# Neighbour sums of a four-part graph network: fp32 products replaced by two float32r products, edge counts in 28 streams, node types packed

**Profiler page.** How to read it: one execution, slowest core, us unless ns; L and a number is a source line. 1 busy time by engine, 2 the same in 40 slices (tenths; PEclk the granted TensorE clock), 3 DMA queues, 4 the chain that set the end, 5 groups by cost and what they waited for, 6 DMA issues and landing times. The chain is left out here.

```text
span 3668.8 us, 41632 instructions
## 1 busy us (share of the span) xinstructions
PE 2547.9 (69%) x11549; PEld 1685.0 (46%) x11549; DVE 1784.8 (49%) x4219; ACT 1086.6 (30%) x2892; POOL 2168.6 (59%) x1938
## 2 busy tenths in 40 slices
PE   1557993666664567993666675536958888868997
PEld 1325662555553335662555563324434444434454
DVE  6543442565554455442565564432028878861102
ACT  0113441222222443441222222431024555540001
POOL 4276556777778777556777778762027777750000
PEclk9975555777777875555777877867979999978998
DMA  9999996888985658996888996565726666637773
GB/s 337 315 362 317 395 393 189 241 264 264 265 252 140 141 116 290 394 392 202 252 262 259 274 264 146 109 164 163 290 74 188 186 184 189 189 96 271 259 252 134
DMA packets 679360, 869.13 MB, mean 237 GB/s; under 512 B 138146, under 2 KB 562153, under 8 KB 639605
## 3 DMA queue, kind: packets, MB, share of 16 engines
q1 hardware_dynamic: 321380, 577.32, 45.3%
q0 software_dynamic: 118784, 157.05, 19.0%
q10 hardware_dynamic: 239008, 132.59, 12.2%
HBM read 438.44 MB, written 428.35 MB: 236 GB/s over the span
## 5 line engine op out<-in xcount | busy, mean ns | idle before, releaser
L1688 POOL DMA_INDIRECT att_rows<-table,kvrow x784 | 796.4, 1016 | 247.5 <-issue 234.0
L1456 POOL DMA_INDIRECT matrix<-count,place x392 | 618.7, 1578 | 286.1 <-DMA matrix<-count,place 198.4
L2215 POOL DMA_INDIRECT msg_rows<-rows,msg_src x392 | 405.3, 1034 | 327.0 <-DMA msg_src<-in_src_pt 207.8
L1538 DVE COPY tab_part<-tab_bank 128x512 f32<-128x512 f32 x400 | 257.4, 686 | 306.5 <-DMA table<-tab_part 277.6
L1746 PE MATMUL att_po<-att_message,att_mate 128*128 128x264 f32 (+1 forms) x1568 | 392.1, 405 | 10.7 <-ACT att_out L1814 4.9
L1579 PE MATMUL tab_bank<-wk,tab_kv 32*128 32x256 f32 x1600 | 363.7, 695 | 26.2 <-DVE tab_part L1538 18.2
L1715 PE MATMUL att_pq<-a,att_mate 128*128 128x128 f32 x1152 | 218.4, 350 | 225.7 <-DVE att_prod L1872 225.6
L1872 DVE TENSOR_TENSOR att_prod<-att_rows,att_pq 128x512 f32<-128x512 f32 x196 | 134.6, 687 | 423.7 <-DMA att_rows<-table,kvrow 423.3
L1746 PEld LDWEIGHTS att_po<-att_message,att_mate 128*128 128x128 f32 x1568 | 303.7, 236 | 64.3 <-DVE att_message L1923 25.8
L1579 PE MATMUL tab_bank<-wv,tab_kv 32*128 32x256 f32 x1600 | 332.4, 617 | 0.0
L1715 PEld LDWEIGHTS att_pq<-a,att_mate 128*128 128x128 f32 x1152 | 198.4, 256 | 253.5 <-issue 249.5
(11 more groups left out here) (405 smaller groups left out, 4223.4 us busy)
## 6 DMA issues: line engine op xcount, KB each, us to landing
table<-tab_part SPq DMA_DIRECT2D x200, 1024.0 KB
gcn_cells<-matrix SPq DMA_DIRECT2D x50, 1568.0 KB
att_sums<-att_out ACTq DMA_DIRECT2D x196, 272.0 KB
nb_cells<-matrix SPq DMA_DIRECT2D x25, 1568.0 KB
a<-query_rows SPq DMA_DIRECT2D x144, 256.0 KB
query_rows<-a SPq DMA_DIRECT2D x16, 1568.0 KB
att_message<-in_ea_rows SPq DMA_DIRECT2D x98, 256.0 KB, 4.0
sums<-att_out ACTq DMA_DIRECT2D x98, 256.0 KB, 6.0
```

What stands on the lines that cost most here:

```text
L1456: nc.gpsimd.indirect_dma_start(D.matrix, bass.IndirectOffsetOnAxis(ap=K.place[:, col:col + 1], axis=0), K.count[:, col:col + 1], None, com ...
L1538: nc.vector.tensor_copy(quad_columns(c // 2, c % 2), bank[c // 2 % 2 * 4 + c % 2][:, :].rearrange("p (n r d) -> p n r d", n=2, d=QUAD)).th ...
L1688: nc.gpsimd.indirect_dma_start(rows[g % RR][:, j, :], None, D.table, bass.IndirectOffsetOnAxis(ap=K.kvrow[:, t:t + 1], axis=0)).then_inc(r ...
L2215: nc.gpsimd.indirect_dma_start(rows[g % RR][:, j, :], None, D.rows, bass.IndirectOffsetOnAxis(ap=src[:, t:t + 1], axis=0)).then_inc(rows_i ...
```

**Timings so far.**

| | us |
|---|---|
| median of 3 runs | 3678.27 (3674.94 to 3678.37) |
| profiled execution, its own time | 3670.51 |
| its span | 3668.8 |
| TensorE busy | 2547.9 (69%) |
| GpSimd busy | 2168.6 (59%) |
| VectorE busy | 1784.8 (49%) |
| ScalarE busy | 1086.6 (30%) |

**Reference program.**

```python
x = _layernorm(x + _L0_gnn_ref(x, ...))   # typed attention, two layers, 16 node types
x = _layernorm(x + _L1_gnn_ref(x, ...))   # neigh = segment_sum(x_comb[src], dst); relu((x_comb + neigh) @ W1 + b1) @ W2 + b2
x = _layernorm(x + _L2_gnn_ref(x, ...))   # messages of edges
x = _layernorm(x + _L3_gnn_ref(x, ...))   # two graph convolutions:

def _gcn_conv(x, W, b, src, dst, edge_norm, num_nodes):
    h = x @ W
    msg = h[src] * edge_norm[:, None]
    agg = jax.ops.segment_sum(msg, dst, num_segments=num_nodes)
    return agg + b
```

**Modification.** The node rows are split before each sum: ScalarE copies them into a float32r tensor (the high part), VectorE subtracts it from the fp32 row (the low part, also float32r). The count matrix is read as float32r. Each block of columns gets two products, one with the high and one with the low rows. The edges are dealt to 28 streams of 14 tiles instead of 8 of 49; a row of the matrix grows from 3,136 to 3,168 numbers, and the adds wait per block of four streams. The number of adds stays 392, but they are shared out over the stages anew. The types of four node tiles are packed into one integer, so that TensorE loads one register for four tiles instead of four.

```diff
-STREAMS = 8
-TURNS = TILES // STREAMS
+STREAMS, BLOCK, SEEK = 28, 4, 8
+TURNS, BLOCKS = TILES // STREAMS, STREAMS // BLOCK
-COUNTS = {"qkv0": range(0, 4), "tab0": range(4, 18), "att0": range(18, 21), "upd0": range(21, 25),
-          "qkv1": range(25, 28), "tab1": range(28, 42), "att1": range(42, 45), "upd1": range(45, TURNS)}
+COUNTS = {"qkv0": range(0, 24), "tab0": range(24, 152), "att0": range(152, 176), "upd0": range(176, 196),
+          "qkv1": range(196, 220), "tab1": range(220, 348), "att1": range(348, 372), "upd1": range(372, TILES)}
-AW = -(-(EXT + STREAMS) // 64) * 64
+AW = -(-(EXT + STREAMS) // 32) * 32
...
+def tile_kinds(nc, K, k):
+    packed = nc.tensor.value_load(K.kinds[0:1, k:k + 1], min_val=0, max_val=NTYPES ** J - 1)
+    return [(packed >> (4 * j)) & (NTYPES - 1) for j in range(J)]
...
+def count_tiles(nc, K, D, pool, tiles, added):
+    for n, col in enumerate(tiles):
+        b = n // BLOCK
+        if n % BLOCK == 0 and b >= BLOCKS:
+            pool.wait_ge(added[b % BLOCKS], 16 * BLOCK * (b // BLOCKS))
         nc.gpsimd.indirect_dma_start(D.matrix, bass.IndirectOffsetOnAxis(ap=K.place[:, col:col + 1], axis=0),
-                                     K.count[:, col:col + 1], None, compute_op=ALU.add).then_inc(added[k], 16)
+                                     K.count[:, col:col + 1], None, compute_op=ALU.add).then_inc(added[b % BLOCKS], 16)
... graph_layers (adjacency alike)
-                return nc.tensor.matmul(acc[c][:, 0:m], rows[:, i, :], cells[(l * NT + i) % R][:, part(c)], start=i == 0, stop=False)
+                return nc.tensor.matmul(acc[c][:, 0:m], own[:, i, :], counts[(l * NT + i) % R][:, even(c)],
+                                        start=i == 0 and own is highs[l], stop=False)
...
-                    for c in range(n):
-                        last = add(l, i, rows, c)
+                    for own in (highs[l], lows[l]):
+                        for c in range(n):
+                            last = add(l, i, own, c)
                     last.then_inc(used, 1)
... ScalarE
+            for k in range(steps):
+                nc.scalar.activation(highs[0][:, tiles(k), :], first[:, tiles(k), :], ACT.Copy).then_inc(topped, 1)
... VectorE
+            def halve(l, k, rows):
+                dve.wait_ge(topped, l * steps + k + 1)
+                nc.vector.tensor_tensor(lows[l][:, tiles(k), :], rows[:, tiles(k), :], highs[l][:, tiles(k), :].bitcast(F32), ALU.subtract).then_inc(halved, 1)
+            for k in range(steps):
+                halve(0, k, first)
```

More of the change, by code:

```diff
@@ L4 @@
 import concourse.mybir as mybir
-F32, I32, BF16, U8 = mybir.dt.float32, mybir.dt.int32, mybir.dt.bfloat16, mybir.dt.uint8
+F32, I32, BF16, U8, F32R = mybir.dt.float32, mybir.dt.int32, mybir.dt.bfloat16, mybir.dt.uint8, mybir.dt.float32r
 ALU = mybir.AluOpType
@@ L128, in constants @@
         pid = s.sb("pid", [P, 1], I32)
-        spare = s.sb("spare", [P, STREAMS], I32)
+        spare = s.sb("spare", [P, STREAMS + SEEK], I32)
         head, tile, part = s.sb("head", [P, P], I32), s.sb("tile", [P, HS], I32), s.sb("part", [P, 1], I32)
@@ L402, in _ @@
             link(nc.vector.tensor_scalar(kind_f[:, :], kind[:, 0:SLOTS], NTYPES - 1.0, None, ALU.min))
-            link(nc.vector.tensor_copy(K.tile_type[:, :], kind_f[:, :]))
+            by_four = kind_f[:, :].rearrange("p (k j) -> p j k", j=J)
+            link(nc.vector.tensor_copy(kinds_f[:, :], by_four[:, J - 1, :]))
+            for j in range(J - 2, -1, -1):
+                link(nc.vector.scalar_tensor_tensor(kinds_f[:, :], kinds_f[:, :], float(NTYPES), by_four[:, j, :], ALU.mult, ALU.add))
+            link(nc.vector.tensor_copy(K.kinds[:, :], kinds_f[:, :]))
             link(nc.vector.tensor_scalar(of_type[:, :], kind_f[0:NTYPES, :], K.pid[0:NTYPES, 0:1], None, ALU.is_equal))
@@ L466, in search_space @@
     S.equal = [s.sb(f"equal{u}", [P, P]) for u in range(2)]
-    S.found, S.again, S.away = (s.sb(x, [P, STREAMS]) for x in ("found", "again", "away"))
+    S.found, S.again, S.away = (s.sb(x, [P, SEEK]) for x in ("found", "again", "away"))
     return S
 def lay_cells(nc, K, pe, S, i, turn):
-    half = STREAMS // 2
+    half = SEEK // 2
     for h in range(2):
@@ L477, in lay_cells @@
         for j in range(half):
-            col = turn * STREAMS + h * half + j
+            col = turn * SEEK + h * half + j
             last = nc.tensor.transpose(S.seek[h][:, j * P:(j + 1) * P], K.cell[:, col:col + 1].broadcast_to([P, P]), K.ident[:, :])
@@ L483, in search @@
 def search(nc, K, dve, S, i, turn):
-    half = STREAMS // 2
-    for k in range(STREAMS):
-        col = turn * STREAMS + k
+    half = SEEK // 2
+    for k in range(SEEK):
+        col = turn * SEEK + k
         if k % half == 0:
@@ L530, in project @@
         flipped, kept = s.sem("flipped"), s.sem("kept")
-        added = [s.sem(f"added{k}") for k in range(STREAMS)]
+        added = [s.sem(f"added{k}") for k in range(BLOCKS)]
         turn = [s.sb(f"turn{u}", [P, W]) for u in range(2)]
@@ L574, in _ @@
                                              bass.IndirectOffsetOnAxis(ap=K.slot[:, t:t + 1], axis=0)).then_inc(fetched[t // J], 16)
-            if len(turns):
-                for k in range(STREAMS):
-                    pool.wait_ge(added[k], 16 * len(turns))
+            await_tiles(pool, turns, added)
         @block.tensor
@@ L591, in _ @@
                 pe.wait_ge(copied, k + 1)
+                kinds = tile_kinds(nc, K, k)
                 for j in range(J):
-                    kind = nc.tensor.value_load(K.tile_type[0:1, k * J + j:k * J + j + 1], min_val=0, max_val=NTYPES - 1)
                     if k >= 1:
@@ L596, in _ @@
                     nc.tensor.matmul(acc[j][:, 0:M], turn[k % 2][:, j * P:(j + 1) * P],
-                                     w[:, bass.ds(kind, 1), :].rearrange("p t o -> p (t o)"), start=True, stop=True).then_inc(mapped, 1)
+                                     w[:, bass.ds(kinds[j], 1), :].rearrange("p t o -> p (t o)"), start=True, stop=True).then_inc(mapped, 1)
                 lay_cells(nc, K, pe, S, k, seeks[k])
@@ L681, in update @@
         feat_in = s.sem("feat_in")
-        turned_in = [s.sem(f"turned_in{k}") for k in range(STREAMS)]
+        turned_in = [s.sem(f"turned_in{k}") for k in range(BLOCKS)]
         hid_out = [s.sem(f"hid_out{v}") for v in range(4)]
@@ L743, in _ @@
                                                  bass.IndirectOffsetOnAxis(ap=K.end_slot[:, t:t + 1], axis=0)).then_inc(fetched[k], 16)
-            count_turns(nc, K, D, pool, turns, turned_in)
-            for k in range(STREAMS):
-                pool.wait_ge(turned_in[k], 16 * len(turns))
+            count_tiles(nc, K, D, pool, turns, turned_in)
+            await_tiles(pool, turns, turned_in)
         @block.tensor
@@ L771, in _ @@
             for k in range(n):
-                kinds = [nc.tensor.value_load(K.tile_type[0:1, k * J + j:k * J + j + 1], min_val=0, max_val=NTYPES - 1)
-                         for j in range(J)]
+                kinds = tile_kinds(nc, K, k)
                 if k + 1 < n:
@@ L1312, in _, with adjacency @@
                 keep(n - 1)
-def adjacency(nc, K, D, tag, rows, out, onehot, relu_bias=None, prepare=None, residual=None, residual_bias=None):
+def adjacency(nc, K, D, tag, rows, out, spare, low_part, relu_bias=None, prepare=None, residual=None, residual_bias=None):
     R = 4
@@ L1323, in adjacency @@
         cells = [s.sb(f"cells{r}", [P, AW]) for r in range(R)]
-        ids = s.sb("ids", [STREAMS, N], I32)
-        ends, span = s.sb("ends", [P, STREAMS]), s.sb("span", [STREAMS, P])
+        ids = spare[0:STREAMS, 0:N + N % 2].bitcast(I32)
+        ends = s.sb("ends", [P, STREAMS])
+        high, low = s.sb("high", [P, NT, P], F32R), low_part[:, :].rearrange("p (t d) -> p t d", d=P)
+        span_high, span_low, marks = s.sb("span_high", [STREAMS, P], F32R), s.sb("span_low", [STREAMS, P], F32R), s.sb("marks", [STREAMS, N + N % 2], F32R)
+        topped, halved, spanned = s.sem("topped"), s.sem("halved"), s.sem("spanned")
         col = s.sb("col", [P, 1])
@@ L1342, in part, with tiles, even @@
             return slice(c * W, min(N, c * W + W))
+        def tiles(k):
+            return slice(k * J, min(NT, k * J + J))
+        steps = -(-NT // J)
+        counts = [cell[:, :].bitcast(F32R) for cell in cells]
+        def even(c):
+            return slice(c * W, min(N + N % 2, c * W + W))
         @block.sync
@@ L1381, in _, with add @@
         def _(pe):
-            def add(i, c):
-                m = part(c).stop - part(c).start
-                return nc.tensor.matmul(acc[c][:, 0:m], rows[:, i, :], cells[i % R][:, part(c)], start=i == 0, stop=False)
+            def add(i, c, own):
+                m = even(c).stop - even(c).start
+                return nc.tensor.matmul(acc[c][:, 0:m], own[:, i, :], counts[i % R][:, even(c)],
+                                        start=i == 0 and own is high, stop=False)
```

(91 more changed lines are left out.)

48 lines of the change are left out of this document (27 added, 21 removed).

**Estimate beforehand.** TensorE was taken to bound the neighbour sums, then the matrix load at 4.4 us a tile. Gains of 75 (graph layers), 30 (first sums), 11 (updates) and 15 (first projection), less 5 (tables), make 126 us: 3552 us, range 3505 to 3625.

**Effect.** New time over old: 0.9538, so faster.

The changed kernel takes 3506.07 us (median of 8 runs, 3494.37 to 3521.79) against 3674.48 us before (8 runs beside it): a ratio of 0.9538, 95% interval 0.952 to 0.9557, some 168 us less. The profiled execution has a span of 3505.2 us against 3668.8.

A forecast was written before the change was run, and what follows sets the result against it.

The forecast's parts named there:

- the cheaper product: Neighbour sums: two one-record products replace one two-record fp32 product; at half cost per record, a tile takes about 2.9 us, not 5.7.
- The forecast's way to a slower kernel: Neighbour sums: float32r records cost as much as fp32, a tile stays at 5.7 us, about 3690 us; slower: 0.06.
- its way between: Neighbour sums: a lower clock on a half-idle TensorE would bring a tile to about 5 us.
- the load becomes the limit: Graph layers: loading a tile's 1.62 MB at about 365 GB/s takes 4.4 us and becomes the limit.
- First layer: First graph layer: 25 tiles fall from 5.7 to 4.4 us each, a gain of 32 us.
- Second: Second graph layer: with four tiles loaded in the pause between the layers, a gain of 48 us.
- The 5 us set aside for splitting the second layer's rows: Graph layers: splitting the second rows costs 5 us, leaving a gain of 75 us.
- First sums: First neighbour sums: one stretch is already bound by DMA, so only the last 18 tiles gain, about 30 us.
- The updates: Both updates: twelve adds fewer take GpSimd off the first one's end; some 6 us there, 5 in the second, 11 us.
- the packed types: Node types packed, on TensorE: no gain, hidden.
- The tables: Table stages: the 32 moved adds go where stores occupy the DMA, a loss of 5 us.
- The first projection: First projection: eight adds fewer come before the gathers, a gain of 15 us.

**Why the forecast of 3552 us was too high.**

The kernel took 3506.07 us, one microsecond above the low end of the forecast's range (3505 to 3625). The way and the mechanism of the main gain were right; the gain was 168 us where 126 were forecast, and the terms of that sum fail one by one.

**The main cause is the cheaper product, as forecast.** The kernel before with only the new neighbour sums, nothing of the counting changed, took 3533.65 us against 3679.72 beside it: 146 us, of the 168 that the whole change brings. An fp32 product of 512 columns leaves two records in the trace, each 429 ns after the one before it at the full clock; a float32r product leaves one, with 233 ns to the next (median). So two float32r products take little over half of one fp32 product: a tile, with its small products, 3.22 us where fp32 took 5.7. The Trainium skill, "TensorE: Matmul & The Clock Gate", section "Wait — 56ns, not 53.3ns?", gives 215.7 ns from start to start for 512 columns at the full clock, and doesn't say there for which type. The 233 ns measured for float32r are somewhat more, and the measurement decides. The forecast's way to a slower kernel, a float32r record as dear as an fp32 record, did not come about. Nor did its way between, a lower clock that brings a tile to 5 us: the granted clock in the first layer was 0.96 and 1.00, nearly all of it the upper level of 2.4 GHz, with TensorE busy for 88 to 90% of the time.

**That the load becomes the limit was right, its size was not.** The forecast took 4.4 us to load a tile, from 365 GB/s. It got this rate from a stretch of the kernel before in which the DMA engines were not full, 339 GB/s at a share of 0.90, divided by the share (which gives 377 GB/s and 4.3 us, not 365 and 4.4). After the change they are full in the first layer (share 1.01) at 422 to 427 GB/s, which makes 1.62 MB 3.84 us; from the ninth tile on, tiles of the first layer follow each other about every 3.8 us, each after a wait for the matrix. With the low products left out, half of TensorE's work, a tile still took 3.80 us. The quotient of rate and share was not the rate at a full share. That rate could be read from the kernel before: the stretch with 339 GB/s is a mean of 430 GB/s at a share of 1.01 in its first 10 us and of some 310 behind them. The Trainium skill, "DMA: Bandwidth & Descriptors", section "Where 436 GB/s comes from", has two ceilings: 435 GB/s for the ports of SBUF, and about 358 GB/s for DRAM, half of a stack's rate for each of two cores, of which it says that the second binds transfers between DRAM and SBUF. The 422 to 428 GB/s here, in a kernel that runs on one core, lie close under the first and above the second; the measurement decides.

**The terms of the sums.** First layer: 32 us forecast, 45 measured. Second: 48 and 49, which is luck. The forecast counted the four tiles loaded ahead as free and 4.4 us for each of the others; measured, the first ten tiles took 33 us at TensorE's own pace of 3.2 us a tile, and the other fifteen came every 3.8 us. With 3.8 us for each of the others, the forecast's reckoning would have given 60. The 5 us set aside for splitting the second layer's rows were not lost: the pause between the layers went from 20.8 to 19.9 us (3357.9 to 3377.8), since ScalarE and VectorE split while the other products of the pause run. The one-hot products at the end, which the forecast left out, are cheaper as well: 8.4 to 3.0 us after the second layer, 8.1 to 2.9 in the first sums. Graph layers together: 75 forecast, 101 measured. First sums: 30 and 41.5. Here the forecast's stretch bound by DMA is there: after five tiles TensorE waits for the matrix, 10.9 us before and 17.7 after. The tiles behind it are 20, not 18, and gain 1.85 us each, 37 in all, where 18 tiles at the forecast's own 1.3 us would have been 23.

**The updates were the term that failed most: 11 us forecast, 37.5 measured.** The forecast compared the end of VectorE's last operation (1306.8) with the end of GpSimd's last add (1312.5) and allowed the difference, 5.7 us. But the next stage opened 8.7 us after GpSimd's end, while it opens 1.0 us after VectorE's: GpSimd was 13.4 us behind, not 5.7. Little of the 8.7 us is the last add landing, which it did 1.5 us after GpSimd's end. Behind it the trace has a DRAIN on GpSimd, an instruction that the profile's views leave out, of 5.9 us. The rest of the gain is VectorE's own end, 5 us earlier within the stage thanks to the packed types, which the forecast put at nothing. With 32 adds put back into each update, the updates took 120.2 and 127.0 us again, against 101.3 and 109.1 with 20. With the packed types alone VectorE ended 5.5 us earlier within the update and the update stayed at 120.3 us. So the packed types gain nothing in the update without the moved adds. Fewer adds without the packed types were not run; by the two ends above they would bring some 13 us in the first update.

**The tables: a small loss forecast, a small loss measured, by luck.** The forecast said that stores fill these stages and that 16 more adds in each would press on them: 5 us. Measured, +5.2 for both. But the stores end nearly 40 us before the next stage opens: from 580 to 600 us GpSimd is the only engine at work, before as after. Its adds end the stage. 28 streams shorten them (2.46 to 2.15 us an add; the time in which an add waits for an earlier one fell from 93 to 40 us in the first table), and the 16 adds moved in lengthen them by the same amount, 112 x 2.46 against 128 x 2.15. What is lost lies behind the last add: the next stage opened 5.5 us after it before and 8.7 after.

```profile
616.78 1.05 POOL L1688 DMA_INDIRECT att_rows<-table,kvrow  x1 [4.61 <-POOLq L76]
```
```profile
617.64 1.05 POOL L1716 DMA_INDIRECT att_rows<-table,kvrow  x1 [7.81 <-POOLq L76]
```

There GpSimd's DRAIN took 0.7 us before and 3.9 after. What sets its length no run isolates; twelve adds fewer in a stage took 1.0 us off it, from 3.9 to 2.9 in a table and from 5.9 to 5.0 in an update. With 116 adds in each table instead of 128, at 32 in each update, the table stages took 23 us less each, more than the 18 to 19 us by which each update grew, and the kernel took 3486.39 us, 20 less than the change as made. These four stages account for 10 of the 17 us between the profiled executions; the rest is not explained.

**The first projection: 15 us forecast, 1.6 measured.** The forecast took it that eight adds fewer ahead of GpSimd's gathers end the stage sooner. GpSimd was done with them 13.5 us earlier, but the stage waits for ScalarE, which first issues 24 loads, over 70 us, single issues taking up to 16 us, and only then copies the keys. Its last issue and first copy after:

```profile
286.98 0.51 ACTq L561 DMA_DIRECT2D wv<-in_L_gnn_Wmsg  x1
287.54 0.60 ACT L648 ACTIVATE key<-qkv_acc 128x512 f32<-128x512 f32 x1 [70.04 <-issue]
```

Before, that copy started at 289.19 us. It hardly moved, and so neither did the stage. This term, too high by 13 us, offset a fifth of the 64 us by which the terms of the updates and of the sums were too low, and the parts between and around the stages grew by 11 us. So the total came out nearer than its terms.

**What stays open.** Between the first sums and the graph layers the kernel after takes 7 us longer (652.1 against 644.9), and the second attention 5 longer, the first 3 shorter, and no run isolated it. Nothing in the change touches the work between the sums and the layers, and that stretch took 639 to 655 us in the profiled executions of the six kernels here; the 655 belong to the kernel before with only the packed types.

**What to carry to other kernels.**

When an engine at full clock sets the pace and the DMA engines are at 0.8 of their share, the new limit after making it cheaper is the rate at a share of 1. Look for a short stretch in which they are full, such as the first microseconds of a stage while its buffers fill, and read the rate there: dividing a rate by its share gave 365 GB/s here, where full stretches of the same trace had 413 and 430. The end of a stage is not the end of each engine's last instruction: the next stage opened 8.7 us after GpSimd's last add in an update and 1.0 us after VectorE's last operation, and the race is between these later times. Before moving small work from one stage into another "because the other is full", look at that stage's last tens of microseconds and see which engine is still busy there.

**What was not expected of the hardware.**

- The loads of the count matrix ran at 422 to 428 GB/s from DRAM, at a DMA share of 1.01. At a share of 0.82 to 0.90 the kernel before had 295 to 339 GB/s, less than in proportion.
- Seven float32r products (six of 512 columns, one of 54) take 1.49 us at the full clock, in one record each. A tile with two products for each block still takes little over half of what fp32 took (3.22 against 5.7 us).
- Adds by indirect DMA cost GpSimd 1.86 us each when nothing waits. With 8 independent streams under a full DMA load they came every 2.46 us, with 28 every 2.15.
- After the adds of a stage GpSimd spent 0.7 to 5.9 us in a DRAIN before the next stage could open: 5.9 after 32 adds in the first update, in all four kernels that have 32 there, and 5.0 after 20, in both that have 20. What sets its length is open.
